# VectorE order and skip term in a state-space stage, and VectorE order in an attention stage

**Trace summary.** One profiled execution on the slowest core, in us unless ns is written; L12 is line 12 of the kernel. 1 busy time (PEld: TensorE's weight loads), 2 busy tenths in 40 slices (PEclk: granted clock), 3 DMA queues, 4 the chain that ended last, 5 costly groups with the idle time before them and its releaser, 6 DMA issues. The chain is left out here.

```text
span 3133.1 us, 58680 instructions
## 1 busy us (share of the span) xinstructions
PE 2699.6 (86%) x18432; PEld 2175.9 (69%) x18433; DVE 2067.8 (66%) x3405; ACT 1636.0 (52%) x4182; POOL 1608.0 (51%) x1477
## 2 busy tenths in 40 slices
PE   5788888888859766999989999599999999589978
PEld 1677777777746514777777777488888888468856
DVE  2698898888965466888878887344444444434455
ACT  1878886888743204888878888411111111123322
POOL 0699998999976533555555655211122211370053
PEclk7899999999989868999999999799999999599989
DMA  3121222112233501111111110311222211574477
GB/s 125 55 85 55 69 82 83 62 62 71 75 98 114 201 22 62 62 49 42 50 55 55 49 42 28 131 51 47 72 78 78 78 62 54 195 225 162 160 239 228
DMA packets 144040, 282.85 MB, mean 90 GB/s; under 512 B 19650, under 2 KB 21186, under 8 KB 143628
## 3 DMA queue, kind: packets, MB, share of 16 engines
q1 hardware_dynamic: 131220, 237.43, 22.9%
q0 software_dynamic: 12544, 41.95, 4.2%
HBM read 188.77 MB, written 90.55 MB: 89 GB/s over the span
## 5 line engine op out<-in xcount | busy, mean ns | idle before, releaser
L352 POOL TENSOR_TENSOR state_out<-state,c_row 128x512 f32<-128x512 f32 x512 | 656.8, 1311 | 68.2 <-DVE state L523 45.2
L523 DVE TENSOR_TENSOR_SCAN state<-decay,drive_ps 128x512 f32<-128x512 f32 x512 | 599.5, 1204 | 88.7 <-PE drive_ps L650 64.6
L1400 POOL TENSOR_TENSOR a_prob<-a_prob,a_inv 128x512 f32<-128x512 f32 x256 | 292.3, 1142 | 295.0 <-DVE a_inv L1597 295.0
L1473 ACT ACTIVATE a_prob<-a_prob,a_top 128x128 f32<-128x128 f32 x1024 | 397.2, 394 | 69.3 <-DVE a_top L1583 68.1
L437 ACT ACTIVATE decay<-delta,a_neg 128x512 f32<-128x512 f32 x512 | 355.2, 715 | 79.8 <-DVE state L523 79.3
L661 PE MATMUL y_ps<-ssm_ident,state_out 128*128 128x128 f32 x2048 | 318.2, 282 | 50.8 <-POOL state_out L352 40.8
L661 PEld LDWEIGHTS y_ps<-ssm_ident,state_out 128*128 128x128 f32 x2048 | 237.2, 144 | 110.3 <-POOL state_out L352 89.8
L2094 ACT CAST f_a_hi<-f_turned 128x512 fp32r<-128x512 f32 x64 | 34.5, 589 | 378.4 <-PE f_turned L2363 378.4
L431 ACT ACTIVATE u_times_b<-delta_xT,bT 128x512 f32<-128x512 f32 x320 | 228.0, 712 | 6.0 <-PE drive_ps L652 5.8
L652 PE MATMUL drive_ps<-ssm_ident,u_times_b 128*128 128x128 f32 x1280 | 202.1, 284 | 25.8 <-ACT u_times_b L431 13.3
L650 PE MATMUL drive_ps<-diag_b,delta_xT 128*128 128x128 f32 x1536 | 206.5, 278 | 6.2 <-issue 3.8
(11 more groups left out here) (362 smaller groups left out, 6774.9 us busy)
## 6 DMA issues: line engine op xcount, KB each, us to landing
c_row<-scratch_c_rows SPq DMA_DIRECT2D x128, 256.0 KB, 3.2
m_x<-scratch_sorted_h SPq DMA_DIRECT2D x72, 256.0 KB, 2.6
scratch_sorted_y<-m_y SPq DMA_DIRECT2D x72, 256.0 KB, 2.3
x_in<-in_x_rows SPq DMA_DIRECT2D x8, 1024.0 KB, 5.7
x_res<-in_x_rows SPq DMA_DIRECT2D x8, 1024.0 KB, 6.3
scratch_x<-x_res SPq DMA_DIRECT2D x8, 1024.0 KB, 5.4
b_x<-scratch_x SPq DMA_DIRECT2D x8, 1024.0 KB, 7.3
scratch_z<-b_z SPq DMA_DIRECT2D x8, 1024.0 KB, 5.2
```

The source lines that it names most:

```text
L352: nc.gpsimd.tensor_tensor(out_n[:, i % RING], state[:, i % RING], c_row[:, n % 4], ALU.mult).then_inc(s["out_done"], 1)
L523: nc.vector.tensor_tensor_scan(state[:, slot], decay[:, slot], drive_ps[bank_of(i)][:], 0.0, ALU.mult, ALU.add).then_inc(s["scan_done"], 1)
L1400: nc.gpsimd.tensor_tensor(prob[:, i], prob[:, i], inv[:, i].rearrange("p (a k) -> p a k", k=1).broadcast_to([P, 4, P]), ALU.mult).then_inc ...
L1473: last = nc.scalar.activation(prob[:, i, k], prob[:, i, k], ACT.Exp, scale=-1.0, bias=top[:, i, k:k + 1], accum_out=sums[:, i, k:k + 1])
```

**Starting point.**

- median of 3 runs: 3135.94 us
- profiled execution, its own time / its span: 3135.05 / 3133.1 us
- TensorE (PE) matmul busy: 2699.6 us, 86%
- VectorE (DVE) busy: 2067.8 us, 66%
- ScalarE (ACT) busy: 1636.0 us, 52%
- GpSimd (POOL) busy: 1608.0 us, 51%
- weighing of the state, L352, POOL, x512: 656.8 us busy, 1311 ns each
- scan, L523, DVE, x512: 599.5 us busy, 1204 ns each
- mask, L1591, DVE, x256: 167.2 us busy, 674 ns each

**Computes.**

```python
# layer 0: state space, h: [8, 512, 512]
h = layernorm(x) * (1 + ca) + sa
dbc = h @ W_in.T                                   # 64 + 16 + 16 columns
delta = softplus(dbc[..., :64] @ W_dt.T + b_dt)
state[t] = exp(delta[t] * A) * state[t-1] + delta[t] * Bm[t] * h[t]      # 16 states per channel
x = x + ga * (sum_n(state * Cm) + h * D)           # h * D is the skip term
...
# layer 1: attention in 4 blocks of 128 tokens, 32 heads of 16
h = layernorm(x) * (1 + ca) + sa
g = h * rsqrt(mean(h * h) + eps) * attn_norm_w
q, k, v = split(g @ w_qkv.T); q, k = rope(q), rope(k)
p = softmax(masked(q @ k.T / 4))
r = h + (p @ v) @ w_o.T
```

**Patch.** In the state-space stage the product `u` moves from GpSimd to VectorE, two units earlier. VectorE no longer scales the gated input by D: TensorE multiplies it with a diagonal matrix of D, made once, in a real float32 matmul in place of a transpose of the scaled copy, at slightly other places. In the attention stage `make_g` stands three operations later (behind two masks and a minimum, ahead of `ctx_low`), `statistics` stands ahead of `finish`, and `invert(T, t, 5)` stands behind `centre` and its continuation, now named `modulate`.

```diff
-    skip_out = m.sb("skip_out", [P, 2, SEQ])
+    skip_diag = m.sb("skip_diag", [P, KT, P])
-    NCONST = 4
+    NCONST = 4 + KT
@@ GpSimd, state space
-        def u_of(f, par, j):
-            pool.wait_ge(s["delta_done"], f * KT + j + 1)
-            at_least(pool, s["misc_full"], f * PIECES)
-            nc.gpsimd.tensor_tensor(u[:, j], delta[:, par, j], gated_h[:, par, j], ALU.mult).then_inc(s["u_done"], 1)
-                if more and i in (30, 32, 34, 36):
-                    u_of(b + 1, 1 - par, (i - 30) // 2)
@@ VectorE, state space
+        for j in range(KT):
+            nc.vector.tensor_scalar(skip_diag[:, j], ident[:], skip[:, j:j + 1], None, ALU.mult).then_inc(s["const_set"], 1)
+        def u_of(f, par, j):
+            dve.wait_ge(s["delta_done"], f * KT + j + 1)
+            at_least(dve, s["misc_full"], f * PIECES)
+            nc.vector.tensor_tensor(u[:, j], delta[:, par, j], gated_h[:, par, j], ALU.mult).then_inc(s["u_done"], 1)
-        def skip_of(b, par, j):
-            at_least(dve, s["skip_summed"], b * KT + j - 1)
-            nc.vector.tensor_scalar(skip_out[:, j % 2], gated_h[:, par, j], skip[:, j:j + 1], None,
-                                    ALU.mult).then_inc(s["skip_done"], 1)
-                if i in (10, 11, 18, 19):
-                    skip_of(b, par, (10, 11, 18, 19).index(i))
+                    if i in (28, 30, 32, 34):
+                        u_of(b + 1, 1 - par, (i - 28) // 2)
@@ TensorE, state space
-        def sum_skip(b, j):
-            pe.wait_ge(s["skip_done"], b * KT + j + 1)
+        def sum_skip(b, par, j):
             for t in range(TT):
-                last = nc.tensor.matmul(y_ps[t][:, j * P:(j + 1) * P], skip_out[:, j % 2, t * P:(t + 1) * P], ident[:],
-                                        start=False, stop=False, is_transpose=True, skip_group_check=True)
+                last = nc.tensor.matmul(y_ps[t][:, j * P:(j + 1) * P], gated_h[:, par, j, t * P:(t + 1) * P], skip_diag[:, j],
+                                        start=False, stop=False, skip_group_check=True)
-                if i in (13, 14, 21, 22):
-                    sum_skip(b, (13, 14, 21, 22).index(i))
+                if i in (14, 15, 21, 23):
+                    sum_skip(b, par, (14, 15, 21, 23).index(i))
@@ VectorE, attention
+        def modulate(F, tf, par):
+            (the second and third operation of centre)
+                masked(T, t, 6)
+                masked(T, t, 7)
+                least(T, t, 6)
                 if edge is None or edge < TILES - 2:
                     make_g(T + 2, (t + 2) % TT)
-                masked(T, t, 6)
                 if edge != 0:
                     ctx_low(T - 1)
-                masked(T, t, 7)
-                least(T, t, 6)
                 least(T, t, 7)
                 if edge is None or edge < TILES - 2:
                     g_low(T + 2)
                 invert(T, t, 4)
                 if edge is None or edge < TILES - 3:
                     front(*ahead)
+                    statistics(*ahead[:2])
                 if edge != 0:
                     finish(T - 1, (t - 1) % TT)
                 if edge is None or edge < TILES - 3:
-                    statistics(*ahead[:2])
+                    centre(*ahead, par ^ ((t + 3) // TT))
+                if edge is None or edge < TILES - 3:
+                    modulate(*ahead[:2], par ^ ((t + 3) // TT))
                 invert(T, t, 5)
-                if edge is None or edge < TILES - 3:
-                    centre(*ahead, par ^ ((t + 3) // TT))
```

More of the change, by code:

```diff
@@ L234, in state_space @@
         "scaled_done", "c_stored", "c_in0", "c_in1", "c_in2", "c_in3", "diag_done", "decay_done", "drive_full", "scan_done", "out_done",
-        "skip_done", "skip_summed", "summed", "x_added")}
+        "skip_summed", "summed", "x_added")}
     block = m.ctx.enter_context(nc.Block())
@@ L361, in step @@
                 diag_of(0, 0, 1)
-                for j in range(KT):
-                    u_of(0, 0, j)
                 rstd_of(1)
@@ L390, in turned_x @@
                 act.wait_ge(s["mod_copied"], f + 1)
-                at_least(act, s["skip_done"], (f - 1) * KT)
+                at_least(act, s["skip_summed"], (f - 1) * KT)
                 at_least(act, s["u_done"], (f - 1) * KT)
@@ L551, in step @@
                     add_soft(0, 0, j)
+                for j in range(KT):
+                    u_of(0, 0, j)
                 for t in range(TT):
@@ L1611, in _ @@
         centre(0, 0, 0, 0)
+        modulate(0, 0, 0)
         make_g(0, 0)
@@ L1615, in _ @@
         centre(1, 1, 0, 0)
+        modulate(1, 1, 0)
         g_low(0)
@@ L1623, in _ @@
         centre(2, 2, 0, 0)
+        modulate(2, 2, 0)
         def batch(b, par, last):
```

**Predicted.** The prediction took GpSimd as nearest its limit in the state-space stage, with VectorE and TensorE close behind, and TensorE, idling for VectorE's late reciprocals, in attention. It summed 3136 - 20 - 38 = 3078 us, range 3045 to 3122 us.

**Effect.** Faster: a run takes 1.6% less time than it did.

The changed kernel takes 3086.92 us (median of 4 runs, 3073.74 to 3090.53), the kernel before in the same comparison 3133.99 us (3131.27 to 3143.73). The ratio is 0.9839, with a 95% interval of 0.9814 to 0.9864. The change is faster, by 47 us.

The account below looks back on a forecast made before the run.

Parts of the forecast that it names:

- 20 us in the state-space stage: State-space stage: GpSimd sheds u, 38.9 us, and half is kept, since VectorE and TensorE stand close behind.
- 38 us in attention: Attention: 1.2 us of TensorE's 1.9 us idle time a tile is saved in 32 tiles, 38 us.
- VectorE reaches the next tile's scores some 2 us sooner: Attention: filled VectorE waits bring late reciprocals sooner, so TensorE's idle time shrinks by 1.2 of 1.9 us a tile.
- TensorE alone the limit: Attention: TensorE's idle time of 1.9 us a tile shrinks until only TensorE bounds the stage.
- Finish between statistics and the centring hides the wait for the rstd: Attention, VectorE: placing finish there hides the 0.84 us wait for the rstd.
- The new order puts a mask, a minimum and g into the first wait: Attention, VectorE: these operations fill its 1.30 us wait for the high part of the context.
- half of the 38.9 us that GpSimd sheds: State-space stage: u leaves GpSimd, the engine nearest its limit; half the relief counts, 20 us.
- The skip term on TensorE: State-space stage: a real float32 matmul replaces each transpose, 0.48 us more apiece, 15 us in all.
- VectorE comes out about even: State-space stage: VectorE loses the skip scaling, 40.5 us, and gains u at about 1 us a piece.
- The rival, g ready too late for TensorE: Attention: g 1 us late every tile, 32 us more, no state-space gain, 3168 us; slower by over 0.5%: 0.07.

Follow-up runs that it names:

- the two whole attention orders: The changed kernel, and a run with its whole VectorE attention order but state space as before: 3094.2 us against 3136.56 us, ratio 0.9864.

**Why the prediction was right, and where it was not.**

The forecast was 3078 us (3045 to 3122 us), from 20 us in the state-space stage and 38 us in attention; measured were 3086.92 us, and in the stages 8.0 and 36.9 us.

**The main cause** is that VectorE's work at the end of each attention tile became shorter, half of it because a product on VectorE no longer collides with GpSimd (with this alone mended the kernel took 3112.64 us against 3136.56). A tile's loop has two parts on VectorE. The tail runs from the low part of the context (what is left of the attention output when ScalarE has rounded off the high part) to the next tile's first mask. The head runs from that mask to the next low part of the context, through ScalarE's exponentials, GpSimd's scaling of the probabilities and TensorE. The tail was 9.5 to 10.0 us and is 7.9 to 8.2 us, in all tiles but one near 1575 us and the last ones; the tails together fell by 44 us. The head rose from 13.95 to 14.36 us in most tiles, but six tiles of before had heads of 15.3 to 15.5 us, in which TensorE's clock fell to the 1.2 GHz level for a while (0.89 in the mean over one such head, 1.00 over the next); in the changed kernel none of these six is left. So the heads together rose by only 4 us. From the first context to the last it was (1981.0 - 1250.1) / 31 = 23.58 us a tile before and (1933.5 - 1243.4) / 31 = 22.26 us after, 41 us in all; some 4 us were lost ahead of the first and behind the last, which leaves the 37.

**Attention, 38 us forecast, 36.9 measured: the size is right, in part by luck, and the mechanism by half.**

- "VectorE reaches the next tile's scores some 2 us sooner, its late reciprocals come sooner, and TensorE's idle time shrinks": right in direction. The tail is 1.3 to 2.0 us shorter, and TensorE's idle time in the stage fell from 70.7 to 50.7 us. The term was 1.2 us of idle time in each of 32 tiles; measured are 20.0 us in all, 0.6 us a tile. The other 16.9 us came off TensorE's busy time (699.24 to 682.32 us for the same 6951 matmuls), which the forecast left out. Nor is TensorE alone the limit now, as the 50.7 us show. The clock is part of the 16.9: the six tiles in which it fell cost 8.2 us before. Such tiles are found in all four kernels whose tail is as long as before (five to eight of them, with TensorE idle for 70.7 to 72.4 us of the stage), and in none of the four whose tail is shorter (idle for 49.9 to 57.7 us). More than this the runs don't show of why the clock fell.
- Finish between statistics and the centring hides the wait for the rstd (finish adds the residual; the rstd is one over the standard deviation, made by GpSimd): right. That wait (0.84 us a tile) is gone, and so is the one of 0.58 us ahead of the statistics, for 0.33 us ahead of the centring. The tail's order whole, with g left in its old place, made the stage 34.0 us shorter, of which the reciprocal alone gives 23.4, so this order gives the other 10.6. It is less than the waits that it hides, as the head is some 0.4 us longer with it.
- "The new order puts a mask, a minimum and g into the first wait" (VectorE's wait for the high part of the context): this step failed as a gain. With that move alone the kernel took 3134.15 us against 3136.56 (ratio 0.999, 0.9979 to 1.0) and the stage 769.4 us against 769.2. The wait for the context is set by the head, so what VectorE does ahead of it is free already. What left the tail came back as waits for the high part of g (0.91 us) and for the output projection (0.30 us), and the tail stayed at 9.98 us in the tile compared.
- A term was missing, the largest: the product with the rstd took 1.45 us only since GpSimd's scaling, released by the fifth reciprocal just ahead of it, ran at the same time. With this reciprocal alone moved behind the sum of squares, the product took 0.75 us, its wait unchanged at 0.84, and the kernel 3112.64 us against 3136.56 (ratio 0.9923, 0.9906 to 0.9939), half of the whole gain. The stage was 23.4 us shorter: 17.2 us in the tails, and 8.3 us in the heads, where the clock no longer fell. It could be read before: a 1.45 us product of 128x512 beside another of the same form and size, the centring, at 0.75 us.

**The state-space stage, 20 us forecast, 8.0 measured: a term mis-sized.** The forecast counted half of the 38.9 us that GpSimd sheds with the product u. With u moved alone the stage was 13.1 us shorter, a third of it, and GpSimd's busy time in it fell by only 23.2 us: its weighing of the state took 667.2 us where it took 656.8, as the 21 weighings that started while VectorE made u took 1.63 us each and the undisturbed ones 1.28. The skip term on TensorE was costed well in busy time (15 us more forecast, 33.8 - 19.2 = 14.6 measured), but it wasn't taken off the gain: moved alone it made the stage 3.6 us longer, though VectorE shed 37 us of busy time by it, and left the kernel's time as it was (ratio 1.0001, 0.9984 to 1.0018). Both together would be 9.5 us by the sum of the two, and are 8.0. The trace shows who waits: in the changed kernel the scans wait 75.1 us for the part of the drive that TensorE makes with a diagonal matrix, where they waited 59.2, and the weighing 33.5 us for TensorE's sums where it waited 18.0. TensorE is busy 705 of 798 us there. That VectorE comes out about even was off too: its busy time fell by 708.50 - 686.76 = 21.7 us, as u took 661 ns apiece and not 1 us; no gain from this is to be seen, as VectorE's 37 us less with the skip term moved alone brought none.

**The rival, g ready too late for TensorE**, forecast at 3168 us, did not come about: with g moved alone TensorE waited for g 0.8 us in the whole stage, and the state-space stage did gain.

What stays open: whether g's place is worth the 3 to 5 us that the traces of the two whole attention orders show over the one with g in its old place (their intervals overlap); why the head grew by 0.4 us, which it did with statistics, finish and centring reordered and not with the reciprocal or g moved alone; how much of TensorE's 16.9 us less of busy time is the clock; and whether the skip term would do better at other places. No run was made for any of these.

**What to carry to other kernels.**

Split a loop at the operation whose wait another engine sets. Work ahead of that wait is free already; only what stands between it and the next release counts. Compare the durations of operations of one form and size: where one is twice as long as its sister, look for what another engine does at that moment. Here, moving the release of the other engine's work by one small operation (23.4 us) was worth more than filling waits (10.6 us). Compare the granted clock of single tiles and not only its mean over a stage, since a shorter wait elsewhere can also give back falls of the clock. When work is shifted to relieve the busiest engine, look at which engine is last in the very units where it lands, and at what the shifted work will collide with.

**What the runs showed of the hardware.**

- VectorE and GpSimd hold each other up until the instruction that came first ends. A product of 128x512 float32 with two inputs in SBUF took 0.75 us alone and 1.40 to 1.45 us when GpSimd's elementwise product or sum was running, and GpSimd's took 1.50 us in place of 1.04 when it came second. The rstd product of 1520.52 us ended at 1521.97, 0.55 us behind the scaling that had started ahead of it.
- The same in the state-space stage: with u on VectorE, a weighing of GpSimd that started inside a u took 1.63 us and not 1.28.
- It can be longer than one instruction. In the kernel before a skip scaling on VectorE took 3.71 us from 420.99 us on, while GpSimd weighed three states in a row, from 420.67 to 424.41 us; others took 0.46 us.
- It hits tiny copies too: the copy of 128x32 modulation columns took some 246 ns before and 1244 ns in the mean after, where one starts at 492.62 us, just behind a weighing that GpSimd began at 492.57.
- A float32 matmul with a diagonal in place of a transpose with the identity is two records in place of one: 256 for the skip term against 128, 33.8 us busy against 19.2.
- Of two heads of the kernel before with the same 117 matmuls, the one in which the granted clock was 0.89 in the mean took 15.27 us, and the one at 1.00 took 13.94.
